# Two graph layers in one kernel: 14 column blocks held in place of 16, nine raw tiles in place of seven, and another share of the low parts for GpSimd

## The chip, the core and the metric

The kernel runs on one core of a Trainium2 chip. The core has five engines that run their own instruction streams and meet at semaphores: TensorE (PE in the profile; its weight loads are PEld), VectorE (DVE), ScalarE (ACT), GpSimd (POOL) and SyncE (SP, which here only issues loads). Sixteen DMA engines move data between HBM and the on-chip memory SBUF. Matmuls write to PSUM.

The metric is the device time of one execution in microseconds (us). Before the change it is 2288.42 us, the median of three runs (2287.3 to 2289.92).

## The reference

Two graph layers over the same dense matrix `adj` of 10000 x 10000 float32, with 128 features, each on a normed input and with a residual:

```python
h = maximum(layernorm(x), 0)
x = x + relu(adj @ (item_feat @ W_item.T + b_item) + (h @ W_user.T + b_user))
h = maximum(layernorm(x), 0)
d = (adj + eye).sum(axis=1) ** -0.5          # 0 where infinite
x = x + (d[:, None] * (adj + eye) * d[None, :]) @ (h @ W.T + b)
```

The second layer needs, for each column of `adj`, the second-layer feature row `s` of that node, and that is known only when the first layer has been summed for it. `adj` (400 MB) doesn't fit on the chip.

## The kernel before

**Tiling.** The rows of `adj` are cut into 20 row blocks `b` of 512 (the last has 272), the columns into 20 column blocks `g` of 512. A column block is two *units* (`u = 2g, 2g+1`): a unit is a tile of 128 x 1024 float32, 512 KB, that holds 256 columns of `adj` for the 512 rows of `b`. 40 units make a row block; one of them, the *edge*, has only 16 columns. Places in a row block are called k, 0 to 39.

**Precision by parts.** A float32 tile is split into a high part (rounded to the type fp32r, by ScalarE) and a low part (the rest, tile minus high part, by VectorE or GpSimd). With features split in the same way, one product takes three fast matmuls: high by high, high by low, low by high; with two 128-row chunks in a unit that is six matmuls of 512 columns (lines 881 to 895). Some column blocks are not split but multiplied whole ("native", line 873: four matmul records a unit). `NATIVES` says how many column blocks are native in each row block: 7, 6, 5, 4, 3, 2 in blocks 1 to 6, one in 7 to 9, none later.

**First pass.** For `b` = 0 to 19, all 40 units are loaded, multiplied with the first layer's features `h` into the PSUM bank z1, and added up by VectorE for the row sums (lines 764 to 779). For column blocks `g < known(b) = min(b, HELD)` the features `s` of the second layer are known and *held* in SBUF (`s_high`, `s_low`), so the same unit is also multiplied with them into z2: twelve matmuls in place of six. I call such units known, the other split units unknown. What z2 has at the end of the block is stored (`part_dram`).

**Second pass.** For `b` = 0 to 19, the units of the column blocks `known(b)` to 19 are loaded again and multiplied with `s` (six matmuls), VectorE making all low parts; the stored part is added, and the block's output is written. The `s` of column blocks from `HELD` on are stored to HBM in the first pass and read back at the places `BACK` of the second pass's block 0, into the space that `h` leaves (lines 657 to 662 and 842 to 848). The stored parts and first-layer outputs come back into `room`, which is SBUF space of `h` too: some by ScalarE's queue, the rest later by GpSimd's queue (lines 457 to 470).

**Order and buffers.** Every engine goes through the units in one order, written out in `PLAN` (`column_blocks` spreads native, known and unknown column blocks evenly). There are `RAW` raw tiles: unit number n goes to tile n mod RAW, and SyncE issues its load only when the unit RAW before it has been used up (lines 388 to 396): summed into the row sums, and its high and low parts made; for a native unit, summed and its matmuls done. SyncE waits in order, so a load that waits holds up all later ones. There are four high tiles and four low tiles (`RING`).

In the first pass a unit whose low part VectorE makes gets a second high part in PSUM (`copy_up`, line 537), so that VectorE reads one input from PSUM. The units of GpSimd are those with `pool` true (line 153): in blocks 1 to 6 (`0 < b < DENSE`) two of three split units, elsewhere those with odd u.

**Block ends.** TensorE starts a block's first matmul when `z_taken` is set (line 950), which ScalarE sets when it has copied z1 of the block before (line 566). ScalarE does that at place k = 3 of the new block, behind its work for places 0 to 2 (lines 606 to 613), and behind the last row sum (line 554). At k = 37 VectorE makes the second-layer features of the block before (`second_features`, lines 733 to 746); their column block stands last in the order, at k = 38 and 39.

Of the kernel before, what the change touches and what calls it, by code (L numbers as in the profile page):

```python
# [22 lines left out]
PACKED = 64 + EDGE  # L23
UNITS = 40
UNIT = 2 * BLOCK
RAW = 7
RING = 4
HELD = 16
AHEAD_OF_LOADS = 6
AHEAD = 3  # L30
DENSE = 7
NATIVES = [8, 7, 6, 5, 4, 3, 2, 1, 1, 1, 0, 0, 0, 0, 0, 0, 0, 0, 0, 0]
NATIVE_ORDER = list(range(18, 10, -1))
BACK = (7, 17, 27)
SCRATCH = 1024
LN_EPS = 1e-5

# [5 lines left out]
def landed(n):  # L43
    return 16 * n
# [16 lines left out]
def known(b):  # L61
    return min(b, HELD)


def native_blocks(b):
    return NATIVE_ORDER[:NATIVES[b]]
# [3 lines left out]
class Unit:  # L70
# [32 lines left out]
    @property  # L103
    def slot(self):
        return self.at % RAW

    @property
    def loads(self):
        return self.at // RAW + 1

# [16 lines left out]
def column_blocks(b):  # L127

    last = [b - 1 if 1 <= b <= HELD else 0]
    left = [g for g in range(BLOCKS) if g not in last]  # L130
    fresh = [g for g in left if g >= known(b)]
    first = ([g for g in fresh if g in native_blocks(b)] or fresh)[:1] if b else []
    left = [g for g in left if g not in first]
    share = sum(lead(b, g) for g in left) / len(left)
    out, have = list(first), 0
    for i in range(len(left)):
        best = min(left, key=lambda g: (abs(have + lead(b, g) - share * (i + 1)), g))
        left.remove(best)
        have += lead(b, best)
        out.append(best)  # L140
    return out + last


def all_units():
    out = []
    splits = natives = highs = 0
    taken = [0, 0]
    for phase in (1, 2):
        for b in range(BLOCKS):
            for g in column_blocks(b) if phase == 1 else range(known(b), BLOCKS):  # L150
                split = phase == 2 or g not in native_blocks(b)
                for u in (2 * g, 2 * g + 1) if g < LAST else (UNITS - 1, UNITS - 2):
                    pool = split and phase == 1 and u < UNITS - 1 and (splits % 3 != 0 if 0 < b < DENSE else u % 2 == 1)
                    out.append(Unit(len(out), phase, b, u, split, splits if split else natives,
                                    phase == 2 or g < known(b), pool, taken[pool], highs))
                    highs += split and u < UNITS - 1
                    taken[pool] += split
                    splits += split
                    natives += not split
    return out  # L160


PLAN = all_units()
SPLITS = [t for t in PLAN if t.split]
HIGHS = [t for t in SPLITS if not t.edge]
# [25 lines left out]
SECOND_PASS = [[t for t in PLAN if t.phase == 2 and t.b == b] for b in range(BLOCKS)]  # L191
ROOMS = [2 * g + k for g in column_blocks(LAST) if LAST - HELD < g < LAST for k in range(2)]
S_ROOMS, X1_ROOMS, PART_ROOMS = ROOMS[:LAST - HELD], ROOMS[LAST - HELD::2], ROOMS[LAST - HELD + 1::2]
SUMMED = sum(t.phase == 1 for t in PLAN)
# [3 lines left out]
def gnn_two_layers(nc, x, adj_main, adj_edge, adj_rest, adj_corner, items, w_item_t, b_item, w_user_t, b_user,  # L198
                   w_out_t, b_out, out):
    ctx = ExitStack()  # L200
    with ctx:
        def sb(name, shape, dt=F32):
            return ctx.enter_context(nc.sbuf_tensor(name, shape, dt))
# [4 lines left out]
        def sem(name):  # L208
            return ctx.enter_context(nc.semaphore(name))

        x1_dram = nc.dram_tensor("x1_dram", (BLOCKS, P, CHUNKS * F), F32, kind="Internal").ap()
        part_dram = nc.dram_tensor("part_dram", (BLOCKS, F, BLOCK), F32, kind="Internal").ap()
        s_dram = nc.dram_tensor("s_dram", (BLOCKS - HELD, P, CHUNKS * F), F32, kind="Internal").ap()

# [3 lines left out]
        room = sb("room", [P, 2 * CHUNKS_OF_ALL * F])  # L218
        s_high = sb("s_high", [P, HELD * CHUNKS * F], F32R)
        s_low = sb("s_low", [P, HELD * CHUNKS * F], F32R)  # L220
        adj_high = [sb(f"adj_high{i}", [P, UNIT], F32R) for i in range(RING)]
        adj_low = [sb(f"adj_low{i}", [P, UNIT], F32R) for i in range(RING)]
        adj_sb = [sb(f"adj{i}", [P, UNIT]) for i in range(RAW)]

# [46 lines left out]
        edge_item_made = sem("edge_item_made")  # L271
        raw_in = [sem(f"raw_in{i}") for i in range(RAW)]
        highs_made = sem("highs_made")
# [48 lines left out]
        def raw_items(i):  # L322

            return item_tmp[i % len(item_tmp)]
# [46 lines left out]
        def second_at(e):  # L371

            return (s_high, s_low, e * CHUNKS * F) if e < HELD else (h_high, h_low, (e - HELD) * CHUNKS * F)
# [3 lines left out]
        def _(sp):  # L377
            for t in PLAN:
                if t.at < UNITS:
                    for i in items_ahead(t.at):  # L380
# [6 lines left out]
                        sp.dma_start(raw_items(i)[:, :], items[ITEMS[i]]).then_inc(items_in[i % len(item_tmp)], 16)  # L387
                if t.at >= RAW:
                    before = PLAN[t.at - RAW]
                    if before.phase == 1:  # L390
# [84 lines left out]
        def _(act):  # L475
# [100 lines left out]
            def load_s(i):  # L576
                act.wait_ge(S["s_stored"], landed(i + 1))
                act.dma_start(room_of(S_ROOMS[i]), s_dram[i]).then_inc(s_in[i], 16)
# [68 lines left out]
            for b in range(BLOCKS):  # L647
                for k, t in enumerate(SECOND_PASS[b]):
                    if b == 0:
                        fill_room(UNITS + k)  # L650
                        if k == 3:
# [4 lines left out]
                            load_s(LAST - HELD - 1)  # L656
                        if k in BACK:
                            i = BACK.index(k)
                            act.wait_ge(s_in[i], landed(1))
# [15 lines left out]
        def _(dve):  # L675
# [83 lines left out]
            def fold_sums(e):  # L759
                dve.wait_ge(S["acc_half"], done(e))  # L760
                dve.tensor_tensor(fold[:, 0:width(e)], acc[:, 0:width(e)], fold[:, 0:width(e)], ALU.add).then_inc(
                    S["fold_made"], 1)
# [73 lines left out]
            for b in range(BLOCKS):  # L836
                units = SECOND_PASS[b]
                for k, t in enumerate(units):
                    if b == 0:
                        if k == 1:  # L840
                            fold_sums(LAST)
                        if k - 1 in BACK:
                            i = BACK.index(k - 1)
                            at = second_at(HELD + i)[2]
# [252 lines left out]
```

## Time and profile before

| | |
|---|---|
| median of 3 runs | 2288.42 us |
| the profiled execution | 2284.52 us, of which the span of the page is 2282.7 us |
| PE busy | 2234.7 us, 98% of the span |
| DVE busy | 2040.7 us, 89% |
| ACT busy | 1646.2 us, 72% |
| POOL busy | 991.5 us, 43% |
| DMA | 662.20 MB, mean 290 GB/s |
| granted TensorE clock, mean | 0.998 |

The first pass ends 1697 us into the span (line 566's last copy starts at 1697.2 us), blocks 1 to 6 lie between 84 and 530 us, and the second pass takes the rest. A matmul of 512 columns is recorded with about 390 ns, but its successor starts sooner, so busy time of PE is more than its work; what a unit costs on PE is read from the starts of successive units. A share of busy time is a mean over the stages; which engine waits for which is read stage by stage.

### The profile page before, as it was taken

What the parts mean: (1) busy time and instruction counts of PE and PEld (TensorE: products, weight loads), DVE (VectorE), ACT (ScalarE), POOL (GpSimd) and SP (SyncE); (2) the same over time, 40 slices, a digit from 0 to 9 for tenths busy, and PEclk for the clock granted to TensorE, in tenths of its full rate; (3) what the DMA queues carried; (4) which work ended last, traced back from release to release, by engine and by line L of the source; (5) the groups of instructions that cost most, each with busy time, mean ns of one, the idle gap of its engine ahead of it and who ended that gap; (6) DMA issues with size and microseconds to landing.
All of it is one profiled execution on the core that took longest, in us unless ns stands there. A gap on an engine that the chain in (4) does not pass through costs nothing.

```text
span 2282.7 us, 32521 instructions
## 1 busy us (share of the span) xinstructions
PE 2234.7 (98%) x10117; PEld 1799.9 (79%) x10117; DVE 2040.7 (89%) x3050; ACT 1646.2 (72%) x1930; POOL 991.5 (43%) x554
## 2 busy tenths in 40 slices
PE   7899999999999999999999999999999999999998
PEld 4566777787788888787888888888897888888887
DVE  7999999899999999879888787878779999899998
ACT  6666666677887877766767676666668777777776
POOL 6665776685556556555454454545430000000000
PEclk9999999999999999999999999999999999999999
DMA  9888888777787777666676666667699999999997
GB/s 383 326 302 312 284 288 305 266 281 270 275 270 267 262 246 259 226 228 224 221 252 212 213 221 201 226 200 232 190 360 365 406 399 392 398 395 397 385 382 282
DMA packets 196653, 662.20 MB, mean 290 GB/s; under 512 B 22576, under 2 KB 23520, under 8 KB 196480
## 3 DMA queue, kind: packets, MB, share of 16 engines
q1 hardware_dynamic: 175808, 620.25, 76.2%
q10 hardware_dynamic: 18144, 31.74, 3.9%
q0 software_dynamic: 2528, 8.14, 0.9%
q8 instruction: 80, 1.31, 0.2%
q14 instruction: 93, 0.76, 0.1%
HBM read 641.94 MB, written 16.01 MB: 288 GB/s over the span
## 4 chain that ended last, share of the span: by engine, by line
PE 76%; DVE 10%; issue 6%; DMA 3%; ACT 2%; POOL 1%; SPq 0%; ACTq 0%; DVEq 0%; POOLq 0%
PE z L885 47%; PE z L892 24%; DVE acc L775 4%; DMA adj<-in_adj_main 3%; DVE adj_low L757 2%; PE z L876 2%; POOL adj_low L425 1%; ACT ps_high L542 1%; PE ps_x L942 1%; ACT adj_high L535 1%; DVE x L720 1%; PE ps_x L907 1%; PE ps_x L929 1%; PE ps_x L927 1%; PE ps_x L928 1%
## 5 line engine op out<-in xcount | busy, mean ns | idle before, releaser
L535 ACT ACTIVATE adj_high<-adj 128x1024 fp32r<-128x1024 f32 (+1 forms) x1116 | 1134.8, 1037 | 321.9 <-PE z L885 98.7
L425 POOL TENSOR_TENSOR adj_low<-adj,adj_high 128x1024 fp32r<-128x1024 f32 (+1 forms) x373 | 876.0, 2355 | 668.5 <-ACT adj_high L535 652.6
L775 DVE TENSOR_TENSOR acc<-acc,adj 128x512 f32<-128x512 f32 (+1 forms) x1492 | 905.3, 674 | 2.2
L885 PE MATMUL z<-adj_high,h_high 128*128 128x512 f32 (+1 forms) x1688 | 668.2, 397 | 18.7 <-POOL h_low L418 9.3
L885 PE MATMUL z<-adj_high,h_low 128*128 128x512 f32 (+1 forms) x1688 | 648.5, 385 | 0.0
L892 PE MATMUL z<-adj_low,h_high 128*128 128x512 f32 (+1 forms) x1688 | 517.1, 388 | 14.3 <-POOL adj_low L425 8.1
L757 DVE TENSOR_TENSOR adj_low<-adj,ps_high 128x1024 fp32r<-128x1024 f32 (+2 forms) x351 | 404.5, 1152 | 138.6 <-ACT ps_high L542 91.3
L757 DVE TENSOR_TENSOR adj_low<-adj,adj_high 128x1024 fp32r<-128x1024 f32 (+1 forms) x412 | 485.7, 1212 | 36.5 <-ACT adj_high L535 26.1
L885 PE MATMUL z<-adj_high,s_high 128*128 128x512 f32 (+1 forms) x1280 | 492.2, 385 | 1.2 <-ACT r_t L566 1.2
L885 PE MATMUL z<-adj_high,s_low 128*128 128x512 f32 (+1 forms) x1280 | 490.6, 384 | 0.0
L542 ACT ACTIVATE ps_high<-adj 128x1024 fp32r<-128x1024 f32 (+2 forms) x351 | 341.1, 972 | 169.8 <-DVE adj_low L757 122.2
L885 PEld LDWEIGHTS z<-adj_high,h_high 128*128 128x128 f32 x1688 | 318.2, 188 | 92.7 <-issue 12.8
L892 PE MATMUL z<-adj_low,s_high 128*128 128x512 f32 (+1 forms) x1280 | 388.2, 384 | 0.3 <-DVE adj_low L757 0.3
L892 PEld LDWEIGHTS z<-adj_low,h_high 128*128 128x128 f32 x1688 | 311.9, 188 | 90.0 <-POOL adj_low L425 18.0
L885 PEld LDWEIGHTS z<-adj_high,h_low 128*128 128x128 f32 x1688 | 318.3, 189 | 65.8 <-issue 6.7
L885 PEld LDWEIGHTS z<-adj_high,s_high 128*128 128x128 f32 x1280 | 240.3, 188 | 49.4 <-ACT r_t L566 1.4
L885 PEld LDWEIGHTS z<-adj_high,s_low 128*128 128x128 f32 x1280 | 240.3, 188 | 47.5
L892 PEld LDWEIGHTS z<-adj_low,s_high 128*128 128x128 f32 x1280 | 238.0, 188 | 49.1 <-DVE adj_low L757 1.6
L466 POOL DMA_DIRECT2D out_dram<-normed x21 | 11.6, 551 | 341.7 <-DVE normed L831 339.8
L462 POOL DMA_DIRECT2D room<-part_dram x6 | 3.2, 538 | 200.5 <-DVE r_t L820 200.5
L876 PE MATMUL z<-adj,s_high 128*128 128x512 f32 x176 | 79.6, 594 | 3.2 <-ACT r_t L566 3.2
L876 PE MATMUL z<-adj,s_low 128*128 128x512 f32 x128 | 61.2, 612 | 2.1 <-ACT r_t L566 2.1
(82 smaller groups left out, 990.3 us busy)
## 6 DMA issues: line engine op xcount, KB each, us to landing
adj<-in_adj_main SPq DMA_DIRECT2D x1146, 512.0 KB, 5.2
adj<-in_adj_rest SPq DMA_DIRECT2D x46, 272.0 KB, 3.7
x_in<-in_x ACTq DMA_DIRECT2D x40, 256.0 KB, 5.2
x_dram<-x ACTq DMA_DIRECT2D x20, 256.0 KB, 2.9
out_dram<-normed POOLq DMA_DIRECT2D x19, 256.0 KB, 5.6
part_dram<-part ACTq DMA_DIRECT2D x18, 256.0 KB, 2.2
room<-x_dram ACTq DMA_DIRECT2D x14, 256.0 KB, 5.8
room<-part_dram ACTq DMA_DIRECT2D x13, 256.0 KB, 5.4
```

The source lines that it names most:

```text
L425: pool.tensor_tensor(low(t), raw(t), high(t).bitcast(F32), ALU.subtract).then_inc(pool_lows, 1)
L535: act.activation(high(t), raw(t), ACT.Copy).then_inc(highs_made, 1)
L542: act.activation(high_in_psum(t).bitcast(F32R), raw(t), ACT.Copy).then_inc(psum_highs, 1)
L720: last = dve.scalar_tensor_tensor(out=x1[0:rows, lo:hi], in0=x1[0:rows, lo:hi], scalar=0.0, in1=x_in[0:rows, lo:hi], op0=ALU.max, op1=ALU.add)
L757: dve.tensor_tensor(low(t), raw(t), known_high, ALU.subtract).then_inc(lows_made, 1)
L775: dve.tensor_tensor(acc[:, at], acc[:, at], raw(t)[:, at], ALU.add).then_inc(row_sums, 1)
L876: last = pe.matmul(z[:, 0:w], chunk(whole_of(t.g), j % CHUNKS)[0:t.rows, :], raw(t)[:, i * w:(i + 1) * w], start=starts and i == 0, stop=e ...
L885: last = pe.matmul(z[:, 0:w], chunk(features[k], first + i)[0:t.rows, :], high(t)[:, i * w:(i + 1) * w], start=starts and i == 0 and k == ...
L892: last = pe.matmul(z[:, 0:w], chunk(features[0], first + i)[0:t.rows, :], low(t)[:, i * w:(i + 1) * w], start=False, stop=ends and i == le ...
L907: last = pe.transpose(ps_t[:, c * P:c * P + rows], chunk(src, c)[0:rows, :], ident[0:rows, 0:rows])
L927: pe.matmul(mix_of(c, rows), fold[:, at], one_bi[:, :], start=True, stop=False)
L928: pe.matmul(mix_of(c, rows)[:, 1:1 + F], r_t[:, at], wi[:, :], start=False, stop=False)
```

## The change

Four numbers are changed. `HELD` goes from 16 to 14: `s` of column blocks 14 and 15 is no longer held, so `known(b)` is at most 14, and the products of these columns in row blocks 15 to 19 move from the first pass to the second. That is column block 14 in five row blocks and 15 in four, 18 units in all, which the second pass loads again (450 units where there were 432). `s` of five column blocks, not three, goes through HBM, at the places in `BACK`. The space of the two held blocks (2 x 2 x 2 KB a partition) takes two more raw tiles: `RAW` goes from 7 to 9. And GpSimd makes three of four low parts in blocks 1 to 6.

```diff
-RAW = 7
+RAW = 9
 RING = 4
-HELD = 16
+HELD = 14
...
-BACK = (7, 17, 27)
+BACK = (5, 10, 15, 20, 25)
...
-                    pool = split and phase == 1 and u < UNITS - 1 and (splits % 3 != 0 if 0 < b < DENSE else u % 2 == 1)
+                    pool = split and phase == 1 and u < UNITS - 1 and (splits % 4 != 0 if 0 < b < DENSE else u % 2 == 1)
```

Low parts by GpSimd in blocks 1 to 6: 16, 18, 19, 20, 22, 23 before; 18, 20, 23, 24, 24, 26 now, 17 more in all, and 17 fewer by VectorE. Unit k = 37, behind the edge, was VectorE's in blocks 2, 3, 5 and 6 and GpSimd's in 1 and 4; now it is GpSimd's in all six. The room for parts and first-layer outputs gets smaller, so 18 loads in place of 12 go by GpSimd's queue in the second pass. PE has the same 7830 instructions, in another order.

SyncE's loads around the start of block 6: the row with `adj_edge` is the edge of block 5 (k = 36), and the row six below it is the load for block 6, k = 2. Before:

```order
L397 DMA adj5<-in_adj_edge 16x512 [waits natives_used,row_sums]
L397 DMA adj6<-in_adj_main 128x1024 [waits pool_lows,highs_made,row_sums]
L397 DMA adj0<-in_adj_main 128x1024 [waits pool_lows,highs_made,row_sums]
L397 DMA adj1<-in_adj_main 128x1024 [waits lows_made,highs_made,row_sums]
L397 DMA adj2<-in_adj_main 128x1024 [waits pool_lows,highs_made,row_sums]
L397 DMA adj3<-in_adj_main 128x1024 [waits natives_used,row_sums]
L397 DMA adj4<-in_adj_main 128x1024 [waits natives_used,row_sums]
```

and now:

```order
L397 DMA adj2<-in_adj_edge 16x512 [waits pool_lows,highs_made,row_sums]
L397 DMA adj3<-in_adj_main 128x1024 [waits natives_used,row_sums]
L397 DMA adj4<-in_adj_main 128x1024 [waits natives_used,row_sums]
L397 DMA adj5<-in_adj_main 128x1024 [waits pool_lows,highs_made,row_sums]
L397 DMA adj6<-in_adj_main 128x1024 [waits pool_lows,highs_made,row_sums]
L397 DMA adj7<-in_adj_main 128x1024 [waits lows_made,highs_made,row_sums]
L397 DMA adj8<-in_adj_main 128x1024 [waits pool_lows,highs_made,row_sums]
```

The loads for k = 1 and 2 of block 6 waited for the matmuls of the native units k = 34 and 35 of block 5; now they wait for the low parts of the split units k = 32 and 33.

VectorE at the end of block 5 (L740 and L743 are `second_features`, L757 a low part, L775 halves of row sums). Before:

```order
L778 TENSOR_TENSOR acc<-acc,adj 16x512
L740 TENSOR_TENSOR s_low<-normed,s_high 128x512
L743 SCALAR_TENSOR_TENSOR x<-normed,d_sb,x 128x128 x4
L757 TENSOR_TENSOR adj_low<-adj,ps_high 128x1024
L775 TENSOR_TENSOR acc<-acc,adj 128x512 x6
```

and now:

```order
L778 TENSOR_TENSOR acc<-acc,adj 16x512
L740 TENSOR_TENSOR s_low<-normed,s_high 128x512
L743 SCALAR_TENSOR_TENSOR x<-normed,d_sb,x 128x128 x4
L775 TENSOR_TENSOR acc<-acc,adj 128x512 x2
L757 TENSOR_TENSOR adj_low<-adj,ps_high 128x1024
L775 TENSOR_TENSOR acc<-acc,adj 128x512 x4
```

The low part behind `second_features` is no longer that of k = 37 but that of k = 38; the one of k = 37 is on GpSimd.

GpSimd from the middle of block 4 to the middle of block 5 (L412 with `rstd_u` stands at k = 4, with `dpow` at k = 13, with `rstd` at k = 16). Before:

```order
L425 TENSOR_TENSOR adj_low<-adj,adj_high 128x1024 x12
L412 TENSOR_TENSOR rstd_u<-var_u,minus_half 128x4
L431 TENSOR_TENSOR shift_u<-minus_u,rstd_u 128x4
L425 TENSOR_TENSOR adj_low<-adj,adj_high 128x1024 x6
L412 TENSOR_TENSOR dpow<-deg,minus_half 128x4
```

and now:

```order
L425 TENSOR_TENSOR adj_low<-adj,adj_high 128x1024 x15
L412 TENSOR_TENSOR rstd_u<-var_u,minus_half 128x4
L431 TENSOR_TENSOR shift_u<-minus_u,rstd_u 128x4
L425 TENSOR_TENSOR adj_low<-adj,adj_high 128x1024 x7
L412 TENSOR_TENSOR dpow<-deg,minus_half 128x4
```

Three more low parts stand between the two small tasks on either side of the block's end, and one more behind.

## Rows read from the trace of the kernel before

**Rows 1.** Stages by windows: blocks 1-6, 7, 8-13, 14-15, 16-18, second pass.
```profile
core 0: us, PE busy (x) PEld busy (x) DVE busy (x) ACT busy (x) POOL busy (x), PEclk, DMA share, GB/s
84.00:530.00 446.00, 432.84 (x1794) 316.53 (x1794) 423.97 (x722) 295.96 (x369) 302.94 (x154) 1.00 0.83 290
530.00:609.00 79.00, 77.19 (x349) 62.10 (x350) 78.34 (x129) 64.26 (x78) 47.00 (x24) 1.00 0.79 272
609.00:1137.00 528.00, 523.87 (x2406) 433.17 (x2404) 483.56 (x773) 400.01 (x477) 293.01 (x149) 1.00 0.73 247
1137.00:1333.00 196.00, 194.60 (x897) 161.80 (x897) 164.26 (x260) 135.83 (x162) 98.43 (x50) 1.00 0.67 221
1333.00:1637.00 304.00, 304.00 (x1402) 253.43 (x1401) 241.62 (x386) 201.42 (x239) 146.70 (x75) 1.00 0.64 209
1697.00:1761.00 64.00, 62.68 (x279) 49.63 (x280) 56.37 (x70) 49.63 (x62) 4.33 (x4) 1.00 0.97 369
1761.00:2283.00 522.00, 513.59 (x2321) 425.57 (x2319) 477.31 (x488) 403.65 (x406) 18.04 (x33) 1.00 0.98 382
```

**Rows 2.** Chain that ended last, in block 17: start us, us, what.
```profile
1498.66 1.81 PE z L885 x8
1500.47 0.91 PE z L892 x4
1501.38 1.81 PE z L885 x8
```

**Rows 3.** The same chain at the end of block 5.
```profile
438.72 3.45 PE z L876 x8
...
442.23 6.22 DMA adj<-in_adj_main
...
449.50 1.04 ACT adj_high L535
...
451.02 0.50 ACT r_t L566
```

**Rows 4.** Waits, blocks 1-6: engine, line <- whom: us, times, longest.
```profile
POOL adj_low L425 <- ACT adj_high L535: 114.7, 47, 8.5
...
ACT ps_high L542 <- DMA adj<-in_adj_main: 33.1, 19, 5.1
ACT adj_high L535 <- DMA adj<-in_adj_main: 31.0, 18, 6.7
...
PEld z L892 <- DVE adj_low L757: 8.7, 10, 2.2
...
PEld z L892 <- POOL adj_low L425: 8.0, 12, 1.6
...
PEld z L876 <- ACT r_t L566: 6.0, 4, 2.5
```

**Rows 5.** Windows: 3 us at the start of block 6.
```profile
452.00:455.00 3.00, 3.00 (x5) 1.19 (x4) 2.90 (x4) 2.52 (x3) 1.38 (x1) 0.55 0.33 127
```

**Rows 6.** Groups of instructions in blocks 1-6, by form: busy us, mean ns.
```profile
L425 POOL TENSOR_TENSOR adj_low<-adj,adj_high 128x1024 fp32r<-128x1024 f32 x118 | 282.2, 2411 | 114.8 <-ACT adj_high L535 114.7
...
L757 DVE TENSOR_TENSOR adj_low<-adj,ps_high 128x1024 fp32r<-128x1024 f32 x62 | 75.0, 1209 | 14.7 <-ACT ps_high L542 14.7
```

**Rows 7.** Timeline, VectorE and GpSimd: start us, us, instruction.
```profile
250.36 2.81 DVE L720 SCALAR_TENSOR_TENSOR x<-x,x_in 128x512 f32<-128x512 f32 x1
250.22 2.40 POOL L425 TENSOR_TENSOR adj_low<-adj,adj_high 128x1024 fp32r<-128x1024 f32 x1
799.13 0.69 DVE L720 SCALAR_TENSOR_TENSOR x<-x,x_in 128x512 f32<-128x512 f32 x1
364.31 2.58 DVE L740 TENSOR_TENSOR s_low<-normed,s_high 128x512 fp32r<-128x512 f32 x1
440.13 0.69 DVE L740 TENSOR_TENSOR s_low<-normed,s_high 128x512 fp32r<-128x512 f32 x1
```

**Rows 8.** Waits in the second pass after its block 0.
```profile
ACT adj_high L535 <- DMA adj<-in_adj_main: 60.4, 183, 1.4
```

## The prediction

> **What bounds the kernel now.** I read the stages first, then the chain of waits for the pace of TensorE, then what the waits in the one weak stage are. By stage [rows 1], TensorE is busy 304.00 of 304 us in blocks 16 to 18, and in the second pass 513.59 of 522 us, the missing 8 us being the end of the program. In blocks 1 to 6 it is busy 432.84 of 446 us, VectorE 423.97, or 95%: here two engines are near their limit.
>
> Busy time hides short stalls, so I work out what TensorE needs. The chain shows a known unit start 2.72 us after the one before [rows 2], twelve matmuls; an unknown unit has six, 1.36 us. A native pair of units takes 3.45 us [rows 3]. A block of 16 to 18 has 32 known and 7 unknown units: 32 x 2.72 + 7 x 1.36 = 96.6 us; it takes 304.0 / 3 = 101.3, so the small matmuls and the edge are 4.8 us a block. Blocks 1 to 6 have 27 native pairs, 6 x 23 unknown and 42 known units: 93.2 + 187.7 + 114.2 + 6 x 4.8 = 423.9 us. They take 446: **22 us of stalls**, 3.7 a block. The waits give them three names [rows 4]: for VectorE's low parts 8.7 us, for GpSimd's 8.0, for ScalarE's copy of z1 at a block's start 6.0, which is 22.7. Block 7 takes 79 us and needs 3.45 + 23 x 1.36 + 14 x 2.72 + 4.8 = 77.6; in blocks 8 to 15 TensorE is idle for 5.5 of 724 us [rows 1].
>
> How a stall at a block's start comes about is seen at the end of block 5 [rows 3]: a native pair ends at 442.2, only then is the next load issued, it takes 6.22 us, ScalarE makes the high part at 449.50 and only behind it, at 451.0, copies z1, for which TensorE waits. The load is for block 6, k = 2, and its tile was held by native unit k = 35, seven units before. Right behind, the granted clock is 0.55 for 3 us [rows 5], the lower of the two levels (1.2 of 2.4 GHz) most of the time: another 1.4 us.
>
> **The change part by part.**
>
> *Nine raw tiles.* The load for block 6, k = 2 no longer waits for native unit 35 but for split unit 33, and the loads that wait for native units are those of k = 3 and 4, which ScalarE treats behind the copy of z1. So the load is issued at least the two native units, 3.45 us, earlier, and since ScalarE waits 33.1 and 31.0 us for loads in these blocks [rows 4], the depth is used elsewhere too. I take the whole of the block starts off: 6.0 us, and the 1.4 us of clock I count in this. Bounds: 0, if VectorE's row sums, for which the copy waits as well, are late in place of the load; 7.4 if the dip goes too. I take 6, by the row of block 5, where ScalarE, VectorE and TensorE all stood behind the load. Elsewhere (blocks 7 to 15) there are 1.4 + 5.5 us to gain; I take 1.
>
> *GpSimd's share.* 17 low parts leave VectorE: 17 x 1.21 = 20.6 us [rows 6], or 3.4 a block, and its 95% become 90%. They add 17 x 2.41 = 41 us to GpSimd [rows 6], which has waited 114.7 us for high parts [rows 4]: room on the mean. ScalarE makes 17 PSUM copies fewer, about 17 us. VectorE's relief should take more than half of TensorE's 8.7 us: I take 5, bounds 0 and 8.7. GpSimd's own 8.0 us can go either way: a split unit is ready for it earlier with nine tiles, but it has three in a row. Three low parts are 7.2 us, while TensorE needs 4 x 1.36 = 5.44 for four unknown units: a run of three loses 1.8 us unless GpSimd has that lead. I take -1, bounds -6 and +21 (12 such runs without a native or known unit in between, by the plan, none absorbed). So blocks 1 to 6 gain 6 + 5 + 1 = **12 us** of 22.
>
> *A price for it is VectorE's own wait.* Its L720 takes 0.69 us when GpSimd has no low part under way, and 2.81 when one began just before; L740 0.69 or 2.58 [rows 7]. Both read two inputs from SBUF, and with GpSimd busy longer more of them will start behind a low part. At k = 37 the unit is now GpSimd's in six blocks where it was in two: four more such waits of about 2 us, 8 us in all, of the 20.6 taken off. That is inside the 5 I take. The Trainium skill (SBUF — State Buffer, "Who interferes with whom") says why: VectorE and GpSimd share one port pair, and whoever holds it shuts the other out for a whole instruction. The trace agrees: 2.81 us is about what was left of the 2.40 us low part plus 0.69. By that rule alone every one of the two meetings a block could cost 2 us, which would be VectorE's relief undone; that is the second rival below.
>
> *14 blocks held.* In row block 15 one pair of units and in 16 to 18 two pairs lose six matmuls each in the first pass: 14 x 1.36 = 19.0 us; in block 19, 272 wide, four units lose about 0.7 each (272/512 of 1.36). The second pass gets the same matmuls, so TensorE's work is the same; 22 us only move. What can change is idle time. First pass: blocks 16 to 18 become like blocks 14 and 15, which are idle 1.4 us in 196 [rows 1], against none: +0.5 a block, **+2** for four blocks (bounds 0 and 4). Second pass: the added units need 0.52 MB in 1.36 us, 386 GB/s, where the pass has a mean of 382 [rows 1] and TensorE isn't held up, though ScalarE meets a late load often and shortly (183 times, 60.4 us [rows 8]). The six more loads into room by GpSimd's queue are 1.6 MB; were the DMA engines the bound at about 390 GB/s, they would cost 4 us; two more raw tiles speak against it: **+0.5**, bounds -1 and +4. VectorE's low part there is 1.21 us against 1.36 on TensorE.
>
> *Two more column blocks read back.* Two ScalarE copies and two subtractions on VectorE, 0.69 us each by the nearest row (L740 [rows 7]), in the stage from 1697 to 1761, where TensorE has 1.3 us idle and VectorE 56.37 of 64 busy [rows 1]: **+0.5**, bounds 0 and 2. The last of five is at k = 25, three units ahead of its use at k = 28.
>
> **The sum** is made against the profiled execution, 2284.5 us (the span of 2282.7 and 1.8 around it), which is 3.9 under the median: -12 - 1 + 2 + 0.5 + 0.5 = **-10 us**. On the median, 2288.4 - 10 = 2278 us.
>
> **The rivals.**
>
> *GpSimd becomes the bound (slower).* Its 135 low parts are 326 us of 446, with the small tasks and their waits some 80%, and it can only work as far ahead as four low tiles let it. Where its lead at a run's start is under 1.8 us, every one of the 12 runs costs TensorE up to 1.8, 21 us, all of them in blocks 3 to 6; ScalarE, which may overwrite a high tile only when its low part is made, would then make VectorE late as well. With the block starts' 6 us and +2 of the rest: 2288.4 + 21 - 6 - 1 + 3 - 8 (the stalls for VectorE's low parts, which no longer come last) = 2297. For it: the three in a row. Against it: its 114.7 us of waiting [rows 4], a quarter of the stage, and native and known units around most runs.
>
> *The shared waits eat the relief.* L720 and L740 each meet a low part in all six blocks: 12 x 2 = 24 us against 12.6 that the long ones cost now (L720 alone 8.6 more than 6 x 0.69), and VectorE gains 8 us in place of 20.6. Then 2 of the 5 us are left, GpSimd's stalls stay, and 2288.4 - 6 - 2 + 3 = 2283. For it: the order at k = 37. Against: a wait of 2 us at k = 37 has two known units, 5.4 us of TensorE, behind it.
>
> *The stalls only change their name.* What TensorE no longer waits for at VectorE it waits for at GpSimd, and the second pass pays 4 us for its loads: -6 - 5 + 5 + 2 + 4 - 2 = -2, 2286, no change.
>
> *All of it goes.* With deeper tiles TensorE is idle in blocks 1 to 6 as little as in 8 to 15, 4 of 22 us, and the clock dip goes: -18 - 1.4 - 3 + 2 = -20, 2268.
>
> **How the numbers follow.** The forecast 55%, its own range 2272 to 2283; GpSimd the bound 11%; the shared waits 13%; a change of name 10%; all of it 11%. A difference of 0.2% (4.6 us, about what can be told from no change) puts the first and the last case, and most of the shared waits, on the faster side: 73%; within 15%; slower 12%. The range of 2266 to 2290 leaves out most of the slow case and a little of the best one.
>
> **What would show it.** Right: blocks 1 to 6 end at 516 to 521 us in place of 530; the waits for line 566 are nearly gone, and no 6 us load stands in the chain at a block's end; VectorE's share there falls to about 90%, GpSimd's rises to 77%; blocks 16 to 18 take about 96.5 us each, with TensorE idle for under 1; the second pass is 22 us longer, no more. Wrong: waits of TensorE for line 425 above 12 us in blocks 1 to 6, runs of L720 and L740 at 2.5 us in every block with low parts late behind them, or a second pass in which TensorE waits for line 535 and its loads.

## The result and the profile after

The changed kernel takes 2261.47 us, the median of four runs (2260.07 to 2263.18), against 2288.19 of before: a ratio of 0.9883, 95% interval 0.9866 to 0.9900, or 26.7 us less. 2278 was forecast, with a range from 2266: the sign was right and the size less than half of what came, 4.5 us outside the range. The profiled execution took 2260.07 us, with a span of 2258.3 in place of 2282.7.

Stages of the changed kernel by windows, in the columns of [rows 1]; the first is blocks 1 to 6, then block 7, 8 to 13, 14 and 15, 16 to 18, the start of the second pass and its rest:

```profile
83.00:509.00 426.00, 424.11 (x1790) 317.01 (x1791) 405.26 (x706) 279.97 (x350) 343.22 (x171) 1.00 0.86 303
509.00:588.00 79.00, 78.02 (x355) 62.79 (x354) 78.46 (x130) 64.28 (x77) 46.86 (x24) 1.00 0.83 283
588.00:1115.00 527.00, 522.86 (x2408) 432.44 (x2406) 484.16 (x774) 400.05 (x477) 293.14 (x149) 1.00 0.72 247
1115.00:1308.00 193.00, 191.60 (x884) 159.31 (x884) 162.50 (x258) 134.27 (x160) 98.46 (x50) 1.00 0.67 225
1308.00:1596.00 288.00, 288.00 (x1328) 239.28 (x1327) 242.28 (x386) 199.69 (x238) 146.66 (x75) 1.00 0.65 221
1654.00:1717.00 63.00, 61.96 (x280) 49.64 (x279) 57.27 (x73) 50.65 (x64) 3.60 (x4) 1.00 0.99 381
1717.00:2259.00 542.00, 536.04 (x2430) 444.58 (x2428) 496.89 (x506) 419.38 (x424) 21.28 (x39) 1.00 0.99 385
```

Against [rows 1], blocks 1 to 6 are 20 us shorter; TensorE is busy for nearly all of them. VectorE's busy time fell by 19 us and GpSimd's rose by 40, about what 17 low parts are worth. By the starts of the z1 copies (line 566) the stages compare so:

| stage | before, us | after, us | difference | the forecast's term |
|---|---|---|---|---|
| blocks 1 to 6 | 445.9 | 425.6 | -20.3 | -12 |
| block 0, blocks 7 to 14 | 84.1 + 704.2 | 83.7 + 702.8 | -1.8 | -1 |
| blocks 15 to 19 | 463.0 | 442.3 | -20.7 | -22 moved, +2 |
| second pass and end | 585.5 | 603.8 | +18.3 | +22 moved, +1 |

Of the 1.8 us in block 0 and blocks 7 to 14, 1.6 lie in block 12, where the kernel before has a stretch at the lower clock (0.50 for 951 to 954 us) and this execution has none. In other runs with the same code in that block the stretch comes and goes, so this term met its forecast by luck.

TensorE needs 423.9 us in blocks 1 to 6 by the prediction's count: 2 us of stalls are left of 22. The waits there, in the form of [rows 4]:

```profile
POOL adj_low L425 <- ACT adj_high L535: 73.7, 37, 4.4
...
ACT adj_high L535 <- DMA adj<-in_adj_main: 8.2, 10, 1.8
...
ACT ps_high L542 <- DMA adj<-in_adj_main: 6.5, 6, 1.8
...
PEld z L892 <- POOL adj_low L425: 2.8, 5, 1.0
...
PEld z L876 <- ACT r_t L566: 1.1, 1, 1.1
```

ScalarE's waits for loads went from 33.1 and 31.0 us to 6.5 and 8.2, TensorE's for VectorE's low parts are no longer listed (8.7 before), those for GpSimd's went from 8.0 to 2.8 although GpSimd makes 17 more, and those at a block's start from 6.0 to 1.1. These three went from 22.7 to 3.9 us. With the stretch at the lower clock at the start of block 6 [rows 5], which is gone too (1.00 in all of the stage), that accounts for the 20.3 us. The chain at the end of block 5, where a 6.22 us load stood [rows 3], now is TensorE alone:

```profile
433.65 0.91 PE z L885 x4
434.55 0.45 PE z L892 x2
435.01 3.43 PE z L876 x8
438.44 0.92 PE z L885 x4
```

### The profile page after: what moved, and what is told of

It reads as the page before. It is cut to its first block, busy times and chain, and to the rows that moved or that the text cites. A ratio compares the mean times of both kernels' runs of the same rounds, so it can differ in the third digit from the quotient of the medians.

```text
span 2258.3 us, 32590 instructions
## 1 busy us (share of the span) xinstructions
PE 2225.5 (99%) x10117; PEld 1800.0 (80%) x10117; DVE 2042.5 (90%) x3051; ACT 1643.4 (73%) x1931; POOL 1034.3 (46%) x577
## 4 chain that ended last, share of the span: by engine, by line
PE 86%; DVE 5%; issue 4%; DMA 2%; ACT 2%; POOL 1%; SPq 0%; ACTq 0%; DVEq 0%; POOLq 0%
PE z L885 52%; PE z L892 26%; PE z L876 4%; DVE acc L775 2%; DMA adj<-in_adj_main 2%; DVE adj_low L757 1%; PE ps_x L927 1%; PE ps_x L942 1%; PE ps_x L929 1%; PE ps_x L928 1%; PE ps_x L907 1%; DVE x L743 1%; POOL adj_low L425 0%; ACT ps_high L542 0%; ACT adj_high L535 0%
## 5 line engine op out<-in xcount | busy, mean ns | idle before, releaser
L425 POOL TENSOR_TENSOR adj_low<-adj,adj_high 128x1024 fp32r<-128x1024 f32 (+1 forms) x390 | 916.7, 2361 | 607.3 <-ACT adj_high L535 590.6
L775 DVE TENSOR_TENSOR acc<-acc,adj 128x512 f32<-128x512 f32 (+1 forms) x1492 | 904.2, 674 | 2.1
L885 PE MATMUL z<-adj_high,h_high 128*128 128x512 f32 (+1 forms) x1848 | 729.5, 396 | 18.1 <-ACT adj_high L535 12.5
L885 PE MATMUL z<-adj_high,h_low 128*128 128x512 f32 (+1 forms) x1848 | 709.0, 385 | 0.0
L892 PE MATMUL z<-adj_low,h_high 128*128 128x512 f32 (+1 forms) x1848 | 563.1, 386 | 8.0 <-POOL adj_low L425 7.7
L757 DVE TENSOR_TENSOR adj_low<-adj,adj_high 128x1024 fp32r<-128x1024 f32 (+1 forms) x430 | 504.6, 1208 | 29.6 <-ACT adj_high L535 8.3
L757 DVE TENSOR_TENSOR adj_low<-adj,ps_high 128x1024 fp32r<-128x1024 f32 (+3 forms) x334 | 383.8, 1149 | 120.0 <-ACT ps_high L542 86.4
L885 PE MATMUL z<-adj_high,s_high 128*128 128x512 f32 (+1 forms) x1120 | 430.5, 385 | 0.7 <-ACT r_t L566 0.7
L885 PE MATMUL z<-adj_high,s_low 128*128 128x512 f32 (+1 forms) x1120 | 429.3, 384 | 0.0
L542 ACT ACTIVATE ps_high<-adj 128x1024 fp32r<-128x1024 f32 (+3 forms) x334 | 323.3, 968 | 121.6 <-DVE adj_low L757 107.7
L892 PEld LDWEIGHTS z<-adj_low,h_high 128*128 128x128 f32 x1848 | 342.7, 188 | 84.6 <-POOL adj_low L425 13.9
L892 PE MATMUL z<-adj_low,s_high 128*128 128x512 f32 (+1 forms) x1120 | 339.3, 384 | 0.0
L876 PEld LDWEIGHTS z<-adj,s_high 128*128 128x128 f32 x176 | 33.1, 189 | 34.0 <-issue 31.1
```

Source lines behind the costliest of these rows:

```text
L425: pool.tensor_tensor(low(t), raw(t), high(t).bitcast(F32), ALU.subtract).then_inc(pool_lows, 1)
L542: act.activation(high_in_psum(t).bitcast(F32R), raw(t), ACT.Copy).then_inc(psum_highs, 1)
L757: dve.tensor_tensor(low(t), raw(t), known_high, ALU.subtract).then_inc(lows_made, 1)
L775: dve.tensor_tensor(acc[:, at], acc[:, at], raw(t)[:, at], ALU.add).then_inc(row_sums, 1)
L876: last = pe.matmul(z[:, 0:w], chunk(whole_of(t.g), j % CHUNKS)[0:t.rows, :], raw(t)[:, i * w:(i + 1) * w], start=starts and i == 0, stop=e ...
L885: last = pe.matmul(z[:, 0:w], chunk(features[k], first + i)[0:t.rows, :], high(t)[:, i * w:(i + 1) * w], start=starts and i == 0 and k == ...
```

## The experiments

Each run's ratio is to the kernel before on the same chip, whose medians there were 2285.3 to 2287.3 us; the row "before" is that of the result. "Blocks 1 to 6" is the time between the first and the seventh z1 copy of one profiled execution. Runs with the same code in these blocks differ by 0.2 us (425.6, 425.7, 425.8), and by 1.3 with seven tiles (445.9, 447.2). A stretch of some 3.4 us at the lower clock, which costs about 1.7 us, lies in these blocks in three executions: before, nine tiles with the old share, and native waits (the last run of the table has three).

| run | median, us | ratio to before | blocks 1 to 6, us |
|---|---|---|---|
| before | 2288.19 | 1 | 445.9 |
| 14 held alone | 2285.23 | 0.9991 [0.9982, 1.0001] | 447.2 |
| 14 held, new share | 2277.91 | 0.9957 [0.9942, 0.9972] | 439.1 |
| 14 held, nine tiles | 2270.43 | 0.9928 [0.9911, 0.9944] | 435.5 |
| the changed kernel | 2261.47 | 0.9883 [0.9866, 0.9900] | 425.6 |
| with eight tiles | 2264.39 | 0.9907 [0.9892, 0.9922] | 427.4 |
| native waits of seven tiles | 2272.16 | 0.9941 [0.9926, 0.9956] | 435.5 |
| native matmuls only | 2271.67 | 0.9929 [0.9913, 0.9946] | 435.1 |
| split waits of seven tiles | 2263.97 | 0.9907 [0.9888, 0.9926] | 426.1 |
| last store late | 2262.68 | 0.9897 [0.9882, 0.9912] | 425.7 |
| unit 37 by VectorE | 2264.82 | 0.9914 [0.9900, 0.9929] | 428.9 |
| new share to block 7 | 2261.77 | 0.9901 [0.9885, 0.9918] | 425.8 |
| one native fewer | 2269.34 | 0.9934 [0.9919, 0.9949] | 433.4 |
| z1 copied a place earlier | 2339.17 | 1.0229 [1.0213, 1.0244] | 458.6 |

**The parts one by one.** From the changed kernel, one or two parts are put back.

```diff
-RAW = 9
+RAW = 7
...
-... (splits % 4 != 0 if 0 < b < DENSE ...
+... (splits % 3 != 0 if 0 < b < DENSE ...
```

14 held alone (both edits): 

> 14 held, seven raw tiles (8 KB a partition left unused), GpSimd's share as before. All theories: blocks 1 to 6 at 446 us. If the last 2.7 us of the end and the second pass's 1 us come from the 12-unit blocks that 14 held blocks make, about 2285; if they come from nine tiles, 2288 or, with later loads into room and more narrow blocks costing something, 2289 to 2291.

Nine tiles and the old share (the second): 

> 14 held, nine raw tiles, GpSimd's share as before (two of three). Blocks 1 to 6 took 446 us before and 425.6 with the whole change, so 20.4 us went there. Theory T (the tiles do it: with nine of them no engine waits for a load that waits for a native unit): blocks 1 to 6 at 427 to 431 us, the whole at 2263 to 2268. Rival V (VectorE's relief does it): 438 to 446, the whole at 2273 to 2283. Rival B (each alone does less than half, together all): about 438, 2274.

The new share and seven tiles (the first): 

> 14 held, seven raw tiles, GpSimd makes three of four low parts in blocks 1 to 6. Theory T: blocks 1 to 6 at 440 to 445 us, the whole no more than 5 us under the run with 14 held alone. Rival V: 428 to 434 us, 12 to 18 under it. Rival B: about 438, 8 under it.

Measured from 14 held alone, blocks 1 to 6 lose 11.7 us by the tiles, 8.1 by the share, and 21.6 by both. Neither part does nearly all, as T and V had it, and neither is worth little without the other. Rival B came nearest: it had the share alone right (438 us forecast), and the tiles alone too small. The two add up to 19.8 us; the 1.8 us more are about what the lower clock cost the execution with nine tiles and the old share, at the start of block 1:

```profile
85.00:88.00 3.00, 3.00 (x5) 1.02 (x4) 2.90 (x6) 2.78 (x4) 2.36 (x1) 0.50 0.36 142
```

TensorE's waits say why both count. With 14 held alone:

```profile
PEld z L892 <- POOL adj_low L425: 10.6, 13, 1.6
PEld z L876 <- ACT r_t L566: 8.2, 4, 2.8
PEld z L892 <- DVE adj_low L757: 6.8, 8, 1.5
```

With nine tiles and the old share:

```profile
PEld z L892 <- DVE adj_low L757: 6.3, 9, 1.5
...
PEld z L892 <- POOL adj_low L425: 5.5, 10, 1.0
...
PEld z L876 <- ACT r_t L566: 1.1, 1, 1.1
```

and with the new share and seven tiles:

```profile
PEld z L892 <- POOL adj_low L425: 8.2, 12, 1.6
...
PEld z L885 <- DVE x L743: 4.0, 3, 1.9
...
PEld z L876 <- ACT r_t L566: 2.8, 4, 1.1
...
PEld z L892 <- DVE adj_low L757: 2.1, 3, 1.1
```

The tiles take away most of the wait at a block's start and half of that for GpSimd, but hardly any of that for VectorE; the share takes away most of that for VectorE and much of the block start's too (why it does the latter wasn't tried). Only with both is VectorE's gone from the list. 14 held alone is 1.9 us under before (2287.11 on that chip) by the medians, with an interval that just takes in no change.

**What holds the tiles.** A wait is added to the changed kernel's load queue for units of blocks 1 to 6, so that part of the loads wait again as with seven tiles:

```diff
+                seven = PLAN[t.at - 7] if t.at >= 7 else None
+                if seven and not seven.split and 0 < seven.b < DENSE:
+                    sp.wait_ge(row_sums, 2 * seven.at + 2)
+                    sp.wait_ge(natives_used, seven.n + 1)
                 sp.dma_start(raw(t), adj_of(t)).then_inc(raw_in[t.slot], 16)
```

> The changed kernel, with one wait added: in blocks 1 to 6 a load waits also, as with seven tiles, for the unit seven before it where that one is native. With nine tiles blocks 1 to 6 took 425.6 us, with seven and the same share 439.2. Theory N (what the tiles bring is that loads no longer stand behind native units): 435 to 439 us, the whole 2270 to 2275. Rival D (any two units more of depth bring it): 429 to 433 us, 2264 to 2268.

The counterpart has `seven.split and seven.phase == 1` and waits for the unit's row sum, high and low part in place of `natives_used`. 

> The counterpart: in blocks 1 to 6 a load waits also, as with seven tiles, for the unit seven before it where that one is split (its row sum and its high and low part). Theory N: 425 to 428 us for blocks 1 to 6, the whole 2261 to 2264. Rival D: 430 to 435 us, 2266 to 2271.

Native waits put 9.9 of the 13.5 us between 439.1 and 425.6 back (about 8.2 without the stretch at the lower clock), split waits 0.5: it is mainly the tiles of native units. Some 3 us come back only with both or are the scatter of single executions; both waits together weren't run. The first edit waits for two things, the row sum and the matmuls, so it was run again without the line for the row sum. 

> As the run with the native waits of seven tiles, but the added wait is for the matmuls of the native unit seven before alone, not for its row sum. That run took blocks 1 to 6 from 425.6 to 435.5 us. If TensorE's native matmuls hold the tiles: 434 to 436 us again, the whole 2269 to 2273. If it was VectorE's row sum of these units: 426 to 430 us, 2261 to 2266.

435.1 us, with no such stretch: the matmuls do it alone. Waits of that run, where the added lines move line 535 to 538, 542 to 545 and 397 to 400; first those of ScalarE, then those of SyncE's queue:

```profile
ACT adj_high L538 <- DMA adj<-in_adj_main: 41.4, 25, 7.1
ACT ps_high L545 <- DMA adj<-in_adj_main: 18.4, 14, 3.7
```

```profile
SPq L399 <- PE z L879: 176.3, 52, 7.5
```

The changed kernel's queue:

```profile
SPq L396 <- PE z L876: 129.3, 54, 5.4
```

SyncE stands 176.3 us in its queue behind native matmuls, 47 more than in the changed kernel, and ScalarE's waits for loads are back at 41.4 and 18.4 us where the changed kernel has 8.2 and 6.5. Neither sum is a price by itself: SyncE waits 129.3 us in the changed kernel at no cost that shows, and with split waits ScalarE waits 40.1 us for loads while blocks 1 to 6 lose 0.5 (ScalarE's lines there are 540 and 547):

```profile
ACT adj_high L540 <- DMA adj<-in_adj_main: 27.5, 23, 3.8
ACT ps_high L547 <- DMA adj<-in_adj_main: 12.6, 12, 2.6
```

Which late load costs, and from what delay on, no run separates. A native unit gives its tile back only when TensorE comes to it, and TensorE is last in the line; a split unit gives it back when its low part is made, up to four units earlier, as the low tiles allow. The queue is served in order, so a load behind a native unit also holds up loads whose tile is free.

**How many tiles.** `RAW = 8` in the changed kernel. 

> The changed kernel with eight raw tiles. Theory N: the load for a block's k = 2 waits for native unit 34 in place of 35, so more than half of the 13.6 us of blocks 1 to 6 is still lost: 432 to 436 us, the whole 2268 to 2272. Rival D: half of it, 431 to 433. If one tile more is all that is needed: 426 to 428 us, 2262 to 2264.

427.4 us in blocks 1 to 6: one tile more brings 11.7 of the 13.5 us, and the expectation of theory N for this run was wrong, though N itself was borne out. The load for a block's k = 2 now waits for the first native unit of a pair and not for the second, 1.72 us later. TensorE waits 1.1 us for the copy of z1, as with nine tiles, so it comes early enough there; why 1.72 us suffice wasn't tried.

**ScalarE's place for the copy of z1.** In the kernel before:

```diff
-                    if k == 3 and b:
+                    if k == 2 and b:
                         if b == 1:
```

> The kernel before with one edit: ScalarE copies the sum z1 of the last block at place k = 2 of the new block in place of k = 3, so the copy no longer stands behind the load for k = 2. If the stall at a block's start is that load (the prediction's 6 us): blocks 1 to 6 at 439 to 442 us, the whole 4 to 7 us faster. If VectorE's row sums hold the copy as well: no difference, 2286 to 2290.

52 us slower, which neither theory had. The timeline of ScalarE at the end of block 7, where its z1 is now copied before the conversions of place 2 of block 8:

```profile
627.58 0.60 ACT L566 ACTIVATE r_t<-z 128x512 f32<-128x512 f32 x1 [1.20 <-PE z L892]
628.94 0.60 ACT L571 ACTIVATE part<-z 128x512 f32<-128x512 f32 x1 [0.76 <-PE z L892]
...
630.00 1.03 ACT L542 ACTIVATE ps_high<-adj 128x1024 fp32r<-128x1024 f32 x1 [0.47 <-ACT part L571]
```

ScalarE stands idle for TensorE's last sums before it makes the first high part of the new block, at 630; VectorE and TensorE then wait for that. The edit put the two conversions of place 2 behind TensorE. In blocks 2 and 5, where GpSimd has place 2 and there is one conversion, the block was 2.0 and 2.7 us shorter than before; all others were longer. About 12 of the 52 us are TensorE's clock: granted was 0.50 in eight stretches, 30.7 us in all, against two of 3.4 us before. The waits at a block's start did go, as the prediction's theory had it, from 6.0 to 1.1 us in blocks 1 to 6, but those for GpSimd rose from 8.0 to 24.6:

```profile
PEld z L892 <- POOL adj_low L425: 24.6, 18, 4.5
...
PEld z L876 <- ACT r_t L566: 1.1, 1, 1.1
```

So the copy does stand behind the work of place 2, but this run can't price the load alone; the runs on the native waits do that better.

**The port pair.** In the changed kernel the low part of k = 37 in blocks 1 to 6 goes back to VectorE (`splits % 4 != 0 and u != UNITS - 2`). 

> The changed kernel with the low part of k = 37 in blocks 1 to 6 back on VectorE (six low parts of the 17). In the changed kernel L740 and L743 wait there for a GpSimd instruction in three of six blocks, about 8 us of VectorE's time in all. If that wait costs TensorE something: blocks 1 to 6 1 to 4 us shorter than 425.6. If VectorE's time there is covered: 425 to 428 us, for six low parts more at 1.21 us on VectorE; the whole 2261 to 2264.

3.3 us more in blocks 1 to 6, over both expectations: six low parts back on VectorE cost 0.55 us each on balance, and what VectorE lost to GpSimd at k = 37 costs nothing that shows. Its time in L720, L740 and L743 in blocks 1 to 6, before and then after, in this order, is in these windows (length, us of VectorE, calls):

```profile
84.00:530.00 446.00, 12.75 (x6) 1.00 0.83 290
84.00:530.00 446.00, 6.04 (x6) 1.00 0.83 290
84.00:530.00 446.00, 8.91 (x24) 1.00 0.83 290
```

```profile
84.00:509.00 425.00, 7.12 (x6) 1.00 0.86 302
84.00:509.00 425.00, 7.78 (x6) 1.00 0.86 302
84.00:509.00 425.00, 11.01 (x24) 1.00 0.86 302
```

L740 and L743 lose 3.8 us more, as the order let expect, but L720 loses 5.6 less: 27.7 us before, 25.9 after. More GpSimd time did not mean more such waits.

**Is there more to have.** Both edits are of the changed kernel: `0 < b <= DENSE`, which takes the new share to block 7, and `NATIVES = [8, 6, 5, 4, 3, 2, 1, ...`, which makes one native column block fewer in each of blocks 1 to 6.

> The changed kernel with GpSimd's share of three in four in block 7 too. Block 7 takes 79.5 us and TensorE needs 77.6; VectorE makes 20 low parts there, then 9. If VectorE holds block 7 up: 77.7 to 78.2 us, the whole 2259 to 2260.5. Rival: GpSimd, with 29 low parts or 70 us of 79, takes its place: 79 to 81 us, 2261 to 2263.

> The changed kernel with one native column block fewer in each of blocks 1 to 6. A native pair costs TensorE 3.45 us and a split one 2.72, so TensorE needs 4.4 us less; VectorE makes 6 low parts more and GpSimd 10 more. If blocks 1 to 6 are now bound by TensorE alone: 421 to 423 us, the whole 2256 to 2259. If VectorE (95% busy there) is as much the bound: 425 to 430, 2261 to 2266.

The first changes nothing (block 7 takes 79.2 us against 79.5), though VectorE is relieved there too, from 78.46 to 72.16 us busy: 

```profile
510.00:589.00 79.00, 77.95 (x356) 63.14 (x355) 72.16 (x119) 54.74 (x68) 70.97 (x35) 1.00 0.81 278
```

The time is within what the rival had, but TensorE's waits for GpSimd in block 7 are 0.5 us. The second takes 4.4 us of work from TensorE and costs 7.8 in blocks 1 to 6. By the plan GpSimd makes 10 low parts more and VectorE 2 (not 6, as expected). TensorE waits for GpSimd, which is the mechanism of the slower rival; of the runs with nine tiles it is large in this one alone:

```profile
PEld z L892 <- POOL adj_low L425: 12.3, 18, 1.1
```

No run beats the changed kernel.

**The end of the program.** In the changed kernel, `finish(LAST - 1)` is put behind the last low part, where it stood before:

```diff
-                        if k == 11:
+                        if k == 11 and b < LAST:
                             finish(b - 1)
...
-            if len(SECOND_PASS[LAST]) < 12:
-                finish(LAST - 1)
+            finish(LAST - 1)
```

> The changed kernel, with the last row block but one finished and stored behind the last low part, as in the kernel before, in place of before it. If the shorter end (5.8 us from the last sum to the end, 8.5 before) comes from that place: 8 to 8.5 us again, the whole 2 to 3 us slower than the changed kernel. Rival: the wait moves to TensorE's last unit and the end stays: no difference over 1 us.

The span from the start of VectorE's last sum (line 820) to the end is 8.5 us before, 5.7 in the changed kernel and 6.7 here; it is 5.7 to 5.8 in six other runs with 14 held, with seven, eight or nine tiles. So about a third of the difference is the place, less than the first theory had: with 12 units in the last row block the output before the last is stored before the last low part, and VectorE waits less for the buffer (1.0 us, 2.4 before and 2.0 here). The chain at the end, before and then in the changed kernel:

```profile
2274.62 2.28 DMA out_dram<-normed
...
2278.17 0.54 POOL out_dram L466
2278.71 1.84 issue
2280.55 0.51 POOL out_dram L466
```

```profile
2251.58 2.31 DMA out_dram<-normed
...
2255.16 1.04 POOL out_dram L466 x2
```

The rest is the 1.84 us pause of GpSimd's queue between the last two stores, which both kernels with 16 held show and none with 14. What it waits for wasn't tried; it stays open.

## Why the prediction was wrong, step by step

**What bounds the kernel: right.** Blocks 1 to 6 held 22 us of stalls by the count, and 20.3 went. The count of what TensorE needs was the best number of the prediction; the case "all of it goes" stood on it, with 11%, and even its 2268 was too high.

**Nine tiles: right in the mechanism, wrong in the size.** "I take the whole of the block starts off: 6.0 us", with the clock counted in this: 4.9 us of waits and the stretch at the lower clock went, which is near it. The step that failed is the next one, TensorE's waits for low parts: the prediction took off 5 of VectorE's 8.7 us and 1 of GpSimd's 8.0, which "can go either way [...] I take -1". All of VectorE's went and 5.2 of GpSimd's, 13.9 us in place of 6. That is 7.9 of the 8.3 us by which blocks 1 to 6 were misjudged. The prediction said "the depth is used elsewhere too" and put no term for it in these blocks; measured, the tiles alone brought 11.7 us there, and with GpSimd's work unchanged they halved TensorE's waits for GpSimd (10.6 to 5.5). A low part that comes late because its tile was loaded late looks in the list like a slow GpSimd. The row that spoke for it was in the prediction: ScalarE waited 64 us for loads in these blocks. It is a sign and no price, as the run with split waits shows.

**GpSimd's share: right in direction, too small.** The prediction had 5 us for VectorE's waits with the relief; alone the share brought 8.1 us in blocks 1 to 6. VectorE's waits went from 6.8 (14 held alone) to 2.1 with it, and to none with the tiles. Runs of three low parts lost nothing that shows: TensorE's waits for GpSimd fell even with seven tiles, from 10.6 to 8.2.

**The price by the port pair: not paid.** The four waits more at k = 37 came in part (3.8 us), fewer at L720 (-5.6) outweighed them, and VectorE's busy time fell by 18.7 of the 20.6 us. The rule (the Trainium skill, SBUF — State Buffer, "Who interferes with whom") and the trace agree in a single meeting, 0.69 against 2.81 us [rows 7]; how many meetings there would be the order did not tell.

**14 blocks held: right in the first pass, too dear in the second.** Blocks 15 to 19 lost 20.7 us where -20 was forecast. The second pass grew by 18.3, not 23, the second miss of the sum: no cost of the added units shows (ScalarE's waits for loads there, 60.4 us before, are gone with nine tiles, but TensorE didn't feel them before either), its first row block took 1.0 us less in place of 0.5 more (1.1 more with 14 held alone), and the end 2.7 less, for which the prediction had no term.

**The sum.** -12, -1, -20, +23 against -20.3, -1.8, -20.7, +18.3. On the medians 2.3 us more went than on the profiled executions: that of before lay 3.7 us under its median, that of after 1.4.

**Rivals.** GpSimd as the bound and the shared waits didn't come; "the stalls only change their name" neither. With a quarter of GpSimd's time unused (114.7 us of waiting) the slower rival deserved less, and "all of it goes" more than 11%. But the slower rival's mechanism isn't far: with one native column block fewer, TensorE waits 12.3 us for GpSimd.

## What to carry to other kernels

When several engines each show small waits, ask first whether some of them wait in turn for one thing: here for loads that stood in order behind tiles which the last engine in the line gives back. Then test it: the sum of an engine's waits for loads did not tell what they cost. Count what the bounding engine needs, unit by unit, and give the case that the whole difference goes a fair chance when a change removes a common cause and relieves the busiest helper as well. Of a ring of buffers, look at which user holds a buffer longest; one tile more at that place was worth nearly as much as two.

## What the runs showed of the hardware

At the very end of the program GpSimd's queue paused 1.84 us between its last two stores in the kernel before (1.83 in the other run with 16 held) and not at all in those with 14; the cause is open. A VectorE instruction with two SBUF inputs (L720) took 0.69 to 2.81 us by when GpSimd had started [rows 7], while VectorE's low parts with one input in PSUM took 1.21 us in the mean [rows 6] and none over 1.22 in the same blocks.
